# A graph network with attention layers: gate, normalization, products and projection by one tile instead of five, a packed slot list, an earlier slot gather and ranks on two engines

**Profile.** One profiled execution on the slowest core, in us unless ns is written; L12 is line 12 of the kernel. 1 busy time (PEld: TensorE's weight loads), 2 busy tenths in 40 slices (PEclk: granted clock), 3 DMA queues, 4 the chain that ended last, 5 costly groups with the idle time before them and its releaser, 6 DMA issues.

```text
span 6014.5 us, 99269 instructions
## 1 busy us (share of the span) xinstructions
PE 3010.6 (50%) x15853; PEld 2674.8 (44%) x15854; DVE 3164.7 (53%) x5727; ACT 1210.5 (20%) x2554; POOL 3533.4 (59%) x3690
## 2 busy tenths in 40 slices
PE   6015976744445455344554563445545534455554
PEld 6015976523444454343544442444444434444443
DVE  4722533325566566356565653565666445665664
ACT  0002310111122223111222231112222311122222
POOL 0220011057777776677777756777777577777773
PEclk9999998856667666665666776656676756666676
DMA  1001245334443443444434434444344244443441
GB/s 56 3 11 47 74 169 187 113 80 106 108 109 100 108 108 91 88 106 107 109 101 107 108 80 97 106 107 107 103 108 107 75 102 107 108 106 104 107 105 39
DMA packets 286736, 580.17 MB, mean 96 GB/s; under 512 B 148699, under 2 KB 151225, under 8 KB 278630
## 3 DMA queue, kind: packets, MB, share of 16 engines
q0 software_dynamic: 174384, 481.78, 31.4%
q1 hardware_dynamic: 112206, 97.12, 5.4%
HBM read 540.35 MB, written 39.48 MB: 96 GB/s over the span
## 4 chain that ended last, share of the span: by engine, by line
POOL 29%; issue 28%; POOLq 13%; PE 12%; DMA 6%; DVE 6%; DVEq 2%; SPq 2%; ACT 1%; ACTq 1%
POOL pool_a L524 27%; POOLq L308 9%; PE psum L1354 4%; DMA pool_a<-kvtab,ids 3%; DMA ids<-slot_ids 2%; PE psum L1374 2%; PE psum L1313 1%; DVE pool_a L660 1%; POOLq L538 1%; PE psum L1425 1%; POOLq L540 1%; PE psum L1461 1%; POOLq L542 1%; SPq L435 1%; PE psum L1445 1%
## 5 line engine op out<-in xcount | busy, mean ns | idle before, releaser
L524 POOL DMA_INDIRECT pool_a<-kvtab,ids x3432 | 3279.5, 956 | 1163.3 <-issue 1049.1
L1461 PE MATMUL psum<-wv,ident 128*128 x8352 | 1829.5, 405 | 2204.2 <-DVE wv L955 2193.4
L1461 PEld LDWEIGHTS psum<-wv,ident 128*128 128x128 f32 x8352 | 1716.0, 302 | 2353.7 <-issue 2353.3
L930 DVE TENSOR_TENSOR prod<-pool_a,psum 128x1024 f32<-128x1024 f32 x464 | 566.0, 1220 | 1228.4 <-SPq L396 1144.1
L1206 ACT ACT_TABLE_LOAD x384 | 492.7, 1283 | 1902.2 <-DVE delta L940 1813.0
L950 DVE TENSOR_TENSOR wv<-pool_a,psum 128x1088 f32 x464 | 597.3, 1287 | 169.4 <-issue 169.4
L936 DVE TENSOR_REDUCE score<-prod 128x1088 f32 x464 | 597.4, 1288 | 104.1 <-issue 104.1
L554 POOL DMA_INDIRECT xtab<-pool_b,posn x50 | 47.9, 959 | 625.3 <-DVEq L737 619.4
L554 POOL DMA_INDIRECT kvtab<-pool_b,posn x100 | 103.3, 1033 | 340.1 <-ACTq L1174 306.9
L1206 ACT ACTIVATE expo<-delta x464 | 121.9, 263 | 756.8 <-DVE delta L940 752.6
L1445 PE MATMUL psum<-turned_work,w 128*128 128x128 f32 x800 | 153.2, 354 | 174.5 <-ACT turned_work L1162 174.5
(11 more groups left out here) (217 smaller groups left out, 3002.4 us busy)
## 6 DMA issues: line engine op xcount, KB each, us to landing
pool_a<-kvtab,ids POOLq DMA_INDIRECT x3432
arena<-counts SPq DMA_DIRECT2D x60, 800.0 KB
counts<-pool_b SPq DMA_DIRECT2D x52, 400.0 KB
pool_a<-counts SPq DMA_DIRECT2D x15, 800.0 KB
ids<-slot_ids SPq DMA_DIRECT2D x464, 4.0 KB
pool_a<-xtab SPq DMA_DIRECT2D x3, 800.0 KB
slot_ids<-pool_b SPq DMA_DIRECT2D x116, 4.0 KB, 1.4
pool_a<-natural SPq DMA_DIRECT2D x1, 1600.0 KB, 6.3
```

The source lines that it names most:

```text
L524: pool.indirect_dma_start(rows[:, u, s, :], None, table, bass.IndirectOffsetOnAxis(ap=ids[:, u, s:s + 1], axis=0)).then_inc(rows_ld[u], 16)
L930: nc.vector.tensor_tensor(prod[:, :, :, 0:DH], kv[:, bass.ds(u, 1), :, 0:HID].rearrange("p u s (h d) -> p (u s) h d", d=DH), q_t.rearrange ...
L1461: mm = nc.tensor.matmul(p_acc[:, 0:HEADS * VW], ident[:, :], wv[:, bass.ds(g % 2, 1), s, :], start=(s == 0), stop=(s == CH))
```

**Timings so far.**

| | before |
|---|---|
| median of three runs | 6000.78 us (5998.92 to 6002.14) |
| profiled execution, its own time | 6016.33 us |
| its span | 6014.5 us |
| mean granted clock of TensorE | 0.72 |
| GpSimd busy | 3533.4 us (59%) |
| VectorE busy | 3164.7 us (53%) |
| TensorE busy | 3010.6 us (50%) |
| ScalarE busy | 1210.5 us (20%) |
| SyncE's slot list stores | 116 of 4.0 KB |
| GpSimd's row gathers | 3432, 956 ns each |

**Computes.**

```python
def sage(x, src, dst, Wl, Wr, b):                # three times, relu behind the first two
    agg = segment_sum(x[src], dst) / maximum(count(dst), 1)
    return agg @ Wl + x @ Wr + b

def conv(h, src, dst, ...):
    q, k, v = (h @ Wq.T + bq)[dst], (h @ Wk.T + bk)[src], (h @ Wv.T + bv)[src]
    alpha = sum(q * k, -1) / sqrt(16)
    a = softmax of alpha over the edges of each dst
    out = segment_sum(a * v, dst)
    x_r = h @ Ws.T + bs
    beta = sigmoid(concat([out, x_r, out - x_r]) @ Wbeta.T)
    return beta * x_r + (1 - beta) * out

x = layernorm(x + sage3(x))
h = gelu(x @ Wi.T + bi)
for i in range(4):
    h = layer_norm(conv(h) + h, ln_g[i], ln_b[i])
    h = h + gelu(h @ W1[i].T + b1[i]) @ W2[i].T + b2[i]
return layernorm(x + h @ Wo.T + bo)
```

**Change tried.** Ranks: even tiles on VectorE, odd tiles on ScalarE (a sum of signs, halved), each rank's scatter as soon as it is there. Feature gathers go behind the slot gathers. VectorE packs the slot list so that chunks follow each other in a row, one DMA stores it, and the list in DRAM lies partition first. Gate, normalization, inner products and projection of a tile follow its sum directly, with lags of one to three tiles; the gate's three weight vectors are folded into two. The minimum of chunks per tile is 3 instead of 2, and results go out by five tiles in each block instead of 20 and 5.

```diff
-        slot_ids = dram("slot_ids", (GMAX + NB, P, CH), I32)
+        slot_ids = dram("slot_ids", (P, GMAX + NB, CH), I32)
...
-                            sp.dma_start(ids[:, u, :], slot_ids[bass.ds(g + u, 1), :, :].rearrange("a p s -> (a p) s")).then_inc(ids_ld[u], 16)
+                            sp.dma_start(ids[:, u, :], slot_ids[:, bass.ds(g + u, 1), :].rearrange("p a s -> p (a s)")).then_inc(ids_ld[u], 16)
...
-                with sp.Fori(0, T) as t:
-                    lo = base(sp, t)
-                    with sp.Fori(lo, base(sp, t + 1)) as g:
-                        at = (t * SS + (g - lo) * CH).with_bounds(min_val=0, max_val=SL - CH)
-                        sp.dma_start(slot_ids[bass.ds(g, 1), :, :].rearrange("a p s -> (a p) s"), slot_list[:, bass.ds(at, CH)]).then_inc(S["lists_st"], 16)
+                sp.dma_start(slot_ids[:, 0:SL // CH, :].rearrange("p g s -> p (g s)"), slot_list).then_inc(S["lists_st"], 16)
...
             for t in range(T):
+                if t in ACT_RANKS:
+                    pool.wait_ge(S["rank_act"], ACT_RANKS.index(t) + 1)
+                else:
+                    pool.wait_ge(S["rank_dve"], t + 1 - sum(a < t for a in ACT_RANKS))
                 pool.indirect_dma_start(posrec, bass.IndirectOffsetOnAxis(ap=rank_i[:, t:t + 1], axis=0),
                                         rec[:, t, :], None).then_inc(S["rec_st"], 16)
...
                     pool.indirect_dma_start(raw64[:, t, :], None, runs,
                                             bass.IndirectOffsetOnAxis(ap=posn[:, t, 1:2], axis=0)).then_inc(S["raw64_ld"], 16)
+                features_in()
...
+            for t in range(T):
+                if t not in ACT_RANKS:
+                    nc.vector.tensor_scalar(greater, keys_bc, nat_col[:, 0, t:t + 1], 0.0, ALU.is_gt, ALU.add,
+                                            accum_out=rank_f[:, t:t + 1])
+                    dve.drain()
+                    nc.vector.tensor_copy(rank_i[:, t:t + 1], rank_f[:, t:t + 1])
+                    dve.drain().then_inc(S["rank_dve"], 1)
...
+                with dve.Fori(0, T) as t:
+                    at = (base(dve, t) * CH).with_bounds(min_val=0, max_val=SL - SS)
+                    nc.vector.tensor_tensor(slot_list[:, bass.ds(at, SS)], slot_f[:, bass.ds(t, 1), :].rearrange("p t s -> p (t s)"),
+                                            slot_v[:, bass.ds(t, 1), :].rearrange("p t s -> p (t s)"), ALU.add)
+                    dve.drain()
+                dve.drain().then_inc(S["lists_ready"], 1)
                 dve.wait_ge(S["halvesT_ready"], PAIRS)
...
+            def gate_logit(t, layer, n):
+
+                ts = tile_at(t)
+                wl = bass.ds(layer, 1)
+                nc.vector.scalar_tensor_tensor(out=weighted[:, :], in0=r_all[:, ts, :].rearrange("p a f -> p (a f)"), scalar=1.0,
+                                               in1=wbeta_bc[:, wl, HID:2 * HID].rearrange("p a f -> p (a f)"),
+                                               op0=ALU.mult, op1=ALU.mult, accum_out=gate[:, 1:2])
+                wait_count(dve, S["acc_saved"], n + 2)
+                accw = acc[:, :].rearrange("p (h w) -> p h w", w=VW)
+                nc.vector.tensor_scalar(rden[:, :], accw[:, :, DH], 1e-16, None, ALU.add)
+                dve.drain()
+                nc.vector.reciprocal(rden[:, :], rden[:, :])
+                dve.drain()
+                nc.vector.scalar_tensor_tensor(out=found[:, :].rearrange("p (h w) -> p h w", w=DH), in0=accw[:, :, 0:DH], scalar=has_edges[:, ts],
+                                               in1=rden[:, :].unsqueeze(2).to_broadcast((P, HEADS, DH)), op0=ALU.mult, op1=ALU.mult)
+                dve.drain()
+                nc.vector.scalar_tensor_tensor(out=weighted[:, :], in0=found[:, :], scalar=1.0,
+                                               in1=wbeta_bc[:, wl, 0:HID].rearrange("p a f -> p (a f)"),
+                                               op0=ALU.mult, op1=ALU.mult, accum_out=gate[:, 0:1])
+                dve.drain().then_inc(S["z_ready"], 1)
+                nc.vector.tensor_tensor(apart[:, :], found[:, :], r_all[:, ts, :].rearrange("p a f -> p (a f)"), ALU.subtract)
+                nc.vector.tensor_tensor(y[:, :], found[:, :], h_all[:, ts, :].rearrange("p a f -> p (a f)"), ALU.add)
+
+            def gated(n):
+
+                wait_count(dve, S["z_done"], n + 1)
...
+                nc.vector.scalar_tensor_tensor(out=y[:, :], in0=apart[:, :], scalar=gate[:, 3:4], in1=y[:, :], op0=ALU.mult, op1=ALU.add)
+                dve.drain()
+                nc.vector.bn_stats(moments[:, 0:6], y[:, :])
+                dve.drain()
+                nc.vector.bn_aggr(moments[:, 6:8], moments[:, 0:6])
+                dve.drain()
+                nc.vector.tensor_scalar(dev[:, 0:1], moments[:, 7:8], 1e-5, None, ALU.add)
+                dve.drain().then_inc(S["var_ready"], 1)
+
+            def normed(i, layer, n):
...
+                wait_count(dve, S["std_done"], n + 2)
+                nc.vector.reciprocal(dev[:, 1:2], dev[:, 0:1])
...
+                dve.drain().then_inc(S["h1_ready"], 1)
...
+                scores(first + 1, ql + 1, layer)
+                weigh(first + 2 * NB, ql, ql + layer * T + t)
+                if i:
+                    gate_logit(t - 1, layer, n - 1)
...
+                with dve.Fori(first + 2, base(dve, t + 1)) as g:
                     ql = layer * total + g
                     scores(g, ql, layer)
                     weigh(g + (2 * NB - 1), ql - 1, ql + layer * T + t - 1)
+                if i:
+                    gated(n - 1)
...
+                if i >= 2:
+                    new_state(t - 2, i - 2, n - 2)
...
+                if i:
+                    normed(i - 1, layer, n - 1)
...
+                gate_logit(T - 1, layer, n)
+                gated(n)
+                normed(G - 1, layer, n)
+                new_state(T - 2, G - 2, n - 1)
+                new_state(T - 1, G - 1, n)
+            results(T // G - 1, LT * T - 1)
...
+            for t in ACT_RANKS:
+                nc.scalar.activation(compared, keys_bc, ACT.Sign, bias=less_key[:, t:t + 1], accum_out=rank_f[:, t:t + 1])
+                act.drain()
+                nc.scalar.activation(rank_i[:, t:t + 1], rank_f[:, t:t + 1], ACT.Copy, scale=0.5, bias=0.5 * (NP - 1))
+                act.drain().then_inc(S["rank_act"], 1)
...
+                n = layer * T + T - 1
+                on = n + T
+                save_sum((layer + 1) * total, n)
+                turned((T - 3) % G, p_turn[1], hT, "hs_turned", "hT_ready", on - 1)
+                turned((T - 2) % G, p_turn[0], h1T, "h1_turned", "h1T_ready", n + 1)
+                gelus((T - 2) % G, n - 1)
+                gate_exp(n)
+                projections(T - 3, on - 2, 1)
+                deviation(n)
+                turned((T - 1) % G, p_turn[0], h1T, "h1_turned", "h1T_ready", n + 2)
+                turned((T - 2) % G, p_turn[1], hT, "hs_turned", "hT_ready", on)
+                gelus((T - 1) % G, n)
+                projections(T - 2, on - 1, 1)
+                turned((T - 1) % G, p_turn[1], hT, "hs_turned", "hT_ready", on + 1)
+                projections(T - 1, on, 1)
+            result_deviations(T // G - 1)
```

More of the change, by code:

```diff
@@ L57, in build @@
     G = next(g for g in (5, 4, 3, 2, 1) if T % g == 0)
-    LAG = G + 2
     XP = -(-G // 2)
-    RESULTS = ((0, T - G), (T - G, T))
+    ACT_RANKS = tuple(t for t in range(T) if t % 2)
     SS = 64
@@ L198, in build @@
         wv = sb("wv", [P, 2, CH + 1, HEADS * VW])
[L200 to L204, removed]
+        acc = sb("acc", [P, HEADS * VW])
+        rden = sb("rden", [P, HEADS])
+        found = sb("found", [P, HID])
+        apart = sb("apart", [P, HID])
+        y = sb("y", [P, HID])
+        weighted = sb("weighted", [P, HID])
+        gate = sb("gate", [P, 4])
+        dev = sb("dev", [P, 2])
+        moments = sb("moments", [P, 8])
         stats = sb("stats", [P, T, 6])
@@ L656, in _ @@
             dve.drain()
[L657 to L661, removed]
+            nc.vector.tensor_scalar(less_key[:, :], nat_col[:, 0, :], -1.0, None, ALU.mult)
+            dve.drain().then_inc(S["less_ready"], 1)
             nc.vector.tensor_copy(rec[:, :, 0], node_i[:, :])
@@ new lines, in new_state, with results @@
+            def new_state(t, i, n):
+                wait_count(dve, S["f2_done"], n + 2)
+                nc.vector.tensor_tensor(hs[:, i, :], f2_out, h1[:, i, :], ALU.add)
+                dve.drain().then_inc(S["hs_ready"], 1)
+                nc.vector.tensor_copy(h_all[:, tile_at(t), :].rearrange("p a f -> p (a f)"), hs[:, i, :])
+            def results(j, n):
+                ts = bass.ds(j * G, G)
+                wait_count(dve, S["kv_ready"], LT * T + (j + 1) * G)
+                dve.drain()
+                nc.vector.scalar_tensor_tensor(out=y_all[:, ts, :], in0=q_all[:, ts, 0:D], scalar=float(DH) ** 0.5, in1=x0[:, ts, :],
```

(135 more changed lines are left out.)

245 lines of the change are left out of this document (79 added, 166 removed).

**Predicted.** GpSimd's gathers were taken to pace the four layers, a chain of single waits the setup before them. 6001 - 202 (setup) - 112 (layer ends) + 15 (pace) = 5702 us, range 5650 to 5780.

**Effect.** Run time went down by 5.2%.

The kernel after takes 5690.98 us (median of four runs, 5686.47 to 5695.07), the kernel before 6001.25 us. The ratio is 0.948 (95% interval 0.947 to 0.950): 310 us less.

The account below looks back on a forecast made before the run.

Parts of the forecast that it names:

- the setup: Before the layers, where a chain of single waits sets the time: 62 + 28 + 112 = 202 us gained.
- the layer ends: From last sum saved to next gather, 58 us falls by 28 us in each of four layers: 112 us gained.
- the pace inside the layers: Inside a layer, tile-by-tile work on VectorE mostly fits into its waits for rows; 15 us added.
- Ranks and gathers: In the setup, positions used 62 us earlier, and slot gathers no longer behind feature gathers, 28 us gained.
- The list: In the setup, 155.5 us of slot list stores become one store, ending TensorE's 124.6 us wait; 112 us after packing.
- The mis-sized term: Packing the slot list on VectorE: 25 steps of about 0.9 us, giving back some 12 us beyond the transposes.
- The step that failed: At layer ends, last sum to next gather was to fall from 58 us to one tile's chain, 30 us.
- The VectorE half of this step: Inside layers, VectorE does perhaps 4 us more per tile, fitting its 11.4 us wait for rows per tile.
- The rival: In the layers, small steps cost over 14 us more per tile, VectorE paces: about 6020 us; chance of slower 0.03.
- The strided ids: Loads of the ids, now strided, could be slower; this belonged to the upper part of the range, without own size.

**Why the prediction was right, and which of its sizes were off.**

The kernel became 310 us faster, from 6001 to 5691 us, because waits went out of two chains that set its time. One is the setup: in the profiled executions the first gather of the attention layers starts at 1074.2 us instead of 1250.7, which is 177 us of the span's 323. The other is the work that is left at the end of each attention layer: the gaps between the layers' gathers and the end shrink by 101 us. The remaining 46 us are shorter stretches of gathers, which the forecast did not see. Runs of parts agree: the tile-by-tile order alone, with the old setup, took 133 us off the kernel before; the earlier ranks and slot gathers, with the new layout of the list, a further 83 us in the same session; the packed list some 100 us, measured across sessions and so good to some 5 us. So the forecast of 5702 us (range 5650 to 5780) held. It held partly by luck, because errors cancelled: against the spans its sum of 299 us had 25 too much from the setup, 11 too much from the layer ends, and 61 too little from the pace inside the layers.

**Ranks and gathers, 90 us forecast: 89.6 measured, with errors in its two halves that cancel.** Ranks on two engines with their scatters beside them were to bring the positions 62 us earlier; it was 66.5. Slot gathers ahead of feature gathers were to gain 28 us, with 3 us from the positions to the slot gathers; it was 23, with 8.8 us. The slots lay in SBUF at 262.1 us instead of 351.7.

**The list, 112 us forecast, 95 measured.** The 116 small stores of the slot list held SyncE's queue for 155.5 us; the stores of the counts (the edge counts that TensorE builds) stood behind them, so TensorE waited 124.6 us for buffers. That was read rightly: with the 116 stores put back alone, the kernel took 5790.8 us, 100 us more, and TensorE waited 124.5 us again. The mis-sized term is the packing that replaces them: 0.9 us a step was an estimate without a row, and a step takes 1.52 us, 0.23 of it work. So the start of the counts comes 30 us later behind the slots' arrival than before, not 12, and of the 124.6 us 95 are gained. About 8 us more were lost in the mean-aggregating layers of the profiled execution, where TensorE waited for loads of counts; three variants of the kernel with the same setup began their gathers at 1066.6 to 1069.8 us, so most of it is not the change's.

**Layer ends, 112 us forecast, 101 measured.** The step that failed is the assumption that only the part behind the last sum changes. From the last sum to the next gather it went from 58 to 31 us at the first layer's end, as forecast (30). But the sum itself now comes 24.9 us behind the last gather, not 17.6: gate and normalization of the tile before stand between its last chunks on VectorE, which is through with them 5.2 us later, and the copy of the sum by ScalarE is waited for 1.9 us longer. So each of three gaps shrinks by 21 us, not 28. The last layer's end shrinks by 37 us, for a reason not in the sum: 20 of 25 output scatters now go out while the last tile's chain still runs. With all results put behind the last state the kernel took 5710 us, 19 us more, and its end 21 us longer.

**Pace inside the layers, 15 us slower forecast, 46 us faster measured.** The VectorE half of this step held: VectorE's wait for rows fell from 1144 to 844 us, 3 us per tile, of which 0.5 is the faster pace itself. So its other work and waits took about 2.5 us more per tile, where 4 were forecast, and found room, with 8.4 us of waiting per tile left. What the step missed is that the old operations over five tiles held up GpSimd, the engine that sets the pace. Gathers take 30 us less in sum (956 to 947 ns), and GpSimd waits 12 us less for ids and 4 us less for issue. All 46 of before's 3432 gathers that last over 1.1 us lie beside VectorE's operations of 640 or 1920 elements with two inputs in SBUF: the gate's product, and the products, sums and differences over five tiles. What these 46 take beyond 947 ns is 32 us in sum, as much as the gathers lost. Operations as long with one input in PSUM, 1.22 and 1.29 us in each chunk, leave a gather at 0.95 us.

The chip's answer is plain: one product of 1920 elements a tile, both inputs in SBUF, costs the kernel after 107 us (across sessions, to some 5 us), of which the gathers' own time is 102; a reduction as long of one SBUF input costs at most some 11 us, not clear of noise, and no gather gets longer than 1.1 us. The Trainium skill says so in "GPSIMD Engine Reference", section Specifications: GpSimd shares its SBUF interfaces with VectorE, with contention when VectorE's instruction has two SBUF inputs or runs in a two-port mode. The traces here agree for two inputs, 2.44 us against 0.94; no run here shows what the two-port mode does to the row gathers. The gather is held, not slowed in proportion: each of the 96 gathers that began during such a product ended 0.81 to 0.83 us behind the product's end, and gathers already under way kept their 0.95 us. The new operations of 128 elements (0.28 to 0.42 us) also have two SBUF inputs, but are too short to matter: one gather of 3432 lasts over 1.1 us.

The rival, that the small steps and their table loads make VectorE set the pace, about 6020 us, needed 14 us more per tile than before; about 2.5 came. The strided ids did not show: stretches are the same, within 1 us, with the old layout and the new.

What stays open: how the 16 us of GpSimd's shorter waits divide between shorter blocks of VectorE's time and the new order, which was not tried by itself; and in which part the 13 us lie by which the two spans differ more than the timed runs.

**What to carry to other kernels.**

A batch over several tiles saves instructions on an engine that has time to spare and is paid at the end of a stage, where the whole batch is the tail: count what stands between the last input and the next stage's start. A queue of many small stores delays what is issued behind it, so look at what shares the queue (116 stores of 4 KB took 155 us; packed, one). And where GpSimd's gathers set the pace, keep VectorE's operations on two SBUF inputs short, or one input in PSUM.

**What the hardware showed that was not expected.**

A gather that takes 0.95 us takes 1.75 to 2.91 us when it begins during a 2.15 us VectorE product of two SBUF tensors, and ends 0.82 us behind the product; 100 such products cost 107 us, and 100 equally long reductions of one tensor at most some 11 us. A step of the VectorE loop that packs the list, with an address from a register, takes 1.52 us for 0.23 us of work.
